# Layer 0 routing: the inverse standard deviations move from GpSimd's power to ScalarE and VectorE

## The edit

GpSimd's power is taken out. VectorE copies the bits of variance + epsilon, read as an integer, into a float tile. ScalarE takes the exponential of that number with a scale and a bias, which is a first guess of the inverse square root. VectorE then takes two Newton steps, six operations, each waiting for the one before. ScalarE's operation is put between the softmax exponentials and the scaling of the values; VectorE's steps stand where it had only waited for GpSimd, ahead of the shifts. The wait of the variances for the previous deviations is gone.

```diff
--- before.py
+++ after.py
@@ -101,6 +101,15 @@
...
+LOG_SLACK = 0.0860713
+GUESS_SCALE = -0.5 * float(np.log(2.0)) / 2.0 ** 23
+GUESS_SHIFT = 0.5 * float(np.log(2.0)) * (127.0 - LOG_SLACK / 2)
+NEAR = 1.5 * (0.25 * float(np.log(2.0)) * LOG_SLACK) ** 2
 
 
 def positions():
@@ -371,7 +380,10 @@
             return ctx.enter_context(nc.sbuf_tensor(name, shape, dt))
         filler0 = sb("filler0", [P, ROW0])
         causal = sb("causal", [P, P])
-        power = sb("power", [P, 2, QUAD])
+        bits = sb("bits_t", [P, 2, QUAD])
+        guess = sb("guess_t", [P, 2, QUAD])
+        near, off = sb("near_t", [P, 2, QUAD]), sb("off_t", [P, 2, QUAD])
+        shift_of = sb("shift_of", [P, 1])
         warm = sb("warm", [P, 1])
         xidx = sb("xidx", [P, TILES], I32)
         wq, wk, wv = sb("wq", [P, D]), sb("wk", [P, D]), sb("wv", [P, D])
@@ -453,7 +465,7 @@
         pT, pQK, pV, pL, pR, pG, pC = ps[0], ps[1], [ps[2], ps[3]], ps[4], ps[5], ps[6], ps[7]
         PLACES = SUPER * CLASSES
         ROUTE_B, ROUTE_C = 23, 4
-        s = sems("a_const a_made a_fill a_dests a_steps a_st a_mv a_ve a_rstd a_shift a_xn a_pT a_xT a_pQ a_pK a_pV a_qT a_kT "
+        s = sems("a_const a_made a_fill a_dests a_steps a_st a_mv a_ve a_bits a_guess a_newton a_rstd a_shift a_xn a_pT a_xT a_pQ a_pK a_pV a_qT a_kT "
                  "a_pL a_max a_prob a_den a_rsum a_vs a_pR a_h a_st1 a_mv1 a_xn1 a_pT1 a_x1T a_pG a_logit "
                  "r_worth r_spread r_a r_less r_exp r_b r_chosen r_fresh r_carry r_low r_high r_tags r_counted r_c r_slots t_step "
                  "t_table t_seam t_reached t_source",
@@ -521,17 +533,6 @@
                     nc.gpsimd.indirect_dma_start(
                         out=H[:, i, :], out_offset=None, in_=A["L0_tok_w"],
                         in_offset=bass.IndirectOffsetOnAxis(ap=xidx[:, i:i + 1], axis=0)).then_inc(got[n % 8], 16)
-
-            def deviations(n):
-
-                both = sets(n)
-                pool.wait_ge(s["a_ve"], made_at(n))
-                if n >= 3:
-                    pool.wait_ge(s["a_xn"], done(n - 3))
-                if n >= 7:
-                    pool.wait_ge(s["a_xn1"], done(n - 7))
-                nc.gpsimd.tensor_tensor(rstds[:, (n + 1) % 4, both], ve[:, both], power[:, both],
-                                        ALU.pow).then_inc(s["a_rstd"], 1)
 
             def scatter(n, part):
 
@@ -590,7 +591,7 @@
             nc.gpsimd.memset(causal[:], 0.0)
             nc.gpsimd.memset(ones[:], 1.0)
             nc.gpsimd.memset(before[:], 1.0)
-            nc.gpsimd.memset(power[:], -0.5).then_inc(s["a_made"], 1)
+            nc.gpsimd.memset(shift_of[:], GUESS_SHIFT).then_inc(s["a_made"], 1)
             pool.wait_ge(s["a_made"], 1)
             nc.gpsimd.affine_select(out=ident[:], in_=ident[:], compare_op=ALU.not_equal, fill=1.0, base=0,
                                     pattern=[[-1, P]], channel_multiplier=1)
@@ -602,13 +603,10 @@
             fetch(0)
             fetch(1)
 
-            deviations(-1)
             more = {0: (2, 3), 1: (4,), 2: (5,), 3: (6, 7), 4: (8, 9), 5: (10, 11), 6: (12, 13), 7: (14,), 8: (15,)}
             for n in range(0, N + 8):
                 if 0 <= n - 8:
                     scatter(n - 8, range(0, QUAD // 2))
-                if n < N + 3:
-                    deviations(n)
                 for m in more.get(n, ()):
                     fetch(m)
                 if n == 1:
@@ -696,11 +694,20 @@
                 reuse(act, s["a_pG"], n, 2)
                 nc.scalar.copy(x1T[:, n % 2, :], pT[:]).then_inc(s["a_x1T"], 1)
 
+            def guessed(n):
+
+                both = sets(n)
+                act.wait_ge(s["a_bits"], made_at(n))
+                nc.scalar.activation(guess[:, both], bits[:, both], ACT.Exp, bias=shift_of[:, 0:1],
+                                     scale=GUESS_SCALE).then_inc(s["a_guess"], 1)
+
             def exponentials(u):
 
                 act.wait_ge(s["r_less"], done(u))
                 nc.scalar.activation(prob[:], work[:], ACT.Exp).then_inc(s["r_exp"], 1)
 
+            act.wait_ge(s["a_made"], 1)
+            guessed(-1)
             for n in range(0, N + 6):
                 if 0 <= n - 1 < N:
                     normalised(n - 1)
@@ -713,6 +720,9 @@
                     exponentials((n - 5) // QUADS)
                 if 0 <= n - 2 < N:
                     probabilities(n - 2)
+                if n < N + 3:
+                    guessed(n)
+                if 0 <= n - 2 < N:
                     values(n - 2)
                 if 0 <= n - 1 < N:
                     keys(n - 1)
@@ -753,9 +763,29 @@
                     dve.wait_ge(s["a_mv"], done(n + 1))
                 if n - 3 >= 0:
                     dve.wait_ge(s["a_mv1"], done(n - 3))
-                if n >= 0:
-                    dve.wait_ge(s["a_rstd"], made_at(n - 1))
                 V.tensor_scalar_add(ve[:, both], moments[:, (n + 1) % 4, both, :, 1], EPS).then_inc(s["a_ve"], 1)
+                dve.wait_ge(s["a_ve"], made_at(n))
+                V.tensor_copy(bits[:, both], ve[:, both].bitcast(I32)).then_inc(s["a_bits"], 1)
+
+            def deviations(n):
+
+                def step(ins, k):
+                    ins.then_inc(s["a_newton"], 1)
+                    dve.wait_ge(s["a_newton"], (n + 1) * 5 + k)
+
+                r, both = (n + 1) % 4, sets(n)
+                v, y, z, w = ve[:, both], guess[:, both], near[:, both], off[:, both]
+                dve.wait_ge(s["a_guess"], made_at(n))
+                step(V.tensor_tensor(z, v, y, ALU.mult), 1)
+                step(V.scalar_tensor_tensor(w, z, -0.5 * (1.0 + NEAR / 2), y, ALU.mult, ALU.mult), 2)
+                step(V.scalar_tensor_tensor(y, w, 1.5 * (1.0 + NEAR / 2), y, ALU.add, ALU.mult), 3)
+                step(V.tensor_tensor(z, v, y, ALU.mult), 4)
+                step(V.scalar_tensor_tensor(w, z, -0.5, y, ALU.mult, ALU.mult), 5)
+                if n >= 3:
+                    dve.wait_ge(s["a_xn"], done(n - 3))
+                if n >= 7:
+                    dve.wait_ge(s["a_xn1"], done(n - 7))
+                V.scalar_tensor_tensor(rstds[:, r, both], w, 1.5, y, ALU.add, ALU.mult).then_inc(s["a_rstd"], 1)
 
             def shifted_by(n):
 
@@ -992,6 +1022,7 @@
                 if QUADS <= m and opens:
                     weighed(m // QUADS - 1)
                 if n < N + 3:
+                    deviations(n)
                     shifted_by(n)
             planned()
             seams()
```

## What the kernel has to compute

```python
def _layernorm(x, axis=-1, eps=1e-05):
    m = jnp.mean(x, axis=axis, keepdims=True)
    v = jnp.var(x, axis=axis, keepdims=True)
    return (x - m) / jnp.sqrt(v + eps)
...
h = _L0_tok_ref(x, L0_tok_w)                                    # gather from a table of 50257 rows
h = h + _L0_attn_ref(_layernorm(h, axis=-1), ...)               # 64 blocks of 128 x 128, causal
h = h + _L0_ffn_ref(_layernorm(h, axis=-1), ...)                # top 2 of 4 groups, top 2 of 4 experts in each
h = h + _L1_attn_ref(_layernorm(h, axis=-1), ...)
h = h + _L1_ffn_ref(_layernorm(h, axis=-1), ...)
```

## Where the time went without the edit

| what | value |
|---|---|
| median of three runs | 1949.28 us |
| the profiled execution, its own time | 1948.68 us |
| its span | 1947.0 us |
| PE busy, whole span | 1644.1 us (84%) |
| DVE busy, whole span | 1055.3 us (54%) |
| ACT busy, whole span | 912.5 us (47%) |
| POOL busy, whole span | 955.0 us (49%) |
| mean granted TensorE clock | 0.906 |

### Profiler output for the unedited kernel

The page is one execution under the profiler, slowest core; times in us unless marked ns, Lnnn a source line. Parts: engine busy times, 40 slices in busy tenths (PEclk is TensorE's granted clock), DMA queues, the critical chain, the costliest instruction groups (busy, mean ns, idle before and its releaser), DMA issues. The chain is left out here.

```text
span 1947.0 us, 45009 instructions
## 1 busy us (share of the span) xinstructions
PE 1644.1 (84%) x13854; PEld 1425.5 (73%) x13854; DVE 1055.3 (54%) x3384; ACT 912.5 (47%) x1864; POOL 955.0 (49%) x988
## 2 busy tenths in 40 slices
PE   5888608999999999999999598999766449999990
PEld 3555408999999999999999364666665338888870
DVE  2577774555555555555553593888588702222214
ACT  4766404444444444444443285666544324444430
POOL 7887773333333455333336452333177735555450
PEclk9988758999999999999999798999766569999995
DMA  3333212221112222121211384333311027666638
GB/s 108 108 110 114 67 57 54 59 58 51 52 51 64 57 66 65 51 65 50 53 39 40 114 282 174 105 100 105 113 53 37 14 55 199 183 166 163 178 103 263
DMA packets 202679, 187.27 MB, mean 96 GB/s; under 512 B 26839, under 2 KB 169189, under 8 KB 200530
## 3 DMA queue, kind: packets, MB, share of 16 engines
q1 hardware_dynamic: 163728, 129.48, 23.6%
q0 software_dynamic: 30128, 46.52, 8.1%
q10 hardware_dynamic: 8594, 8.40, 1.3%
HBM read 114.39 MB, written 78.99 MB: 99 GB/s over the span
## 5 line engine op out<-in xcount | busy, mean ns | idle before, releaser
L1248 POOL DMA_INDIRECT YT<-e_y_t,e_place x131 | 132.6, 1012 | 385.3 <-DVE e_y_t L1418 371.6
L1320 PE MATMUL ps<-w,e_g_t 128*128 (+1 forms) x2256 | 300.4, 276 | 0.0
L1349 ACT ACTIVATE e_gate_t<-ps 128x512 f32<-128x512 f32 x282 | 168.4, 597 | 273.2 <-PE ps L1289 271.6
L1289 PE MATMUL ps<-e_xT,e_w1s 128*128 128x128 f32 x2096 | 278.8, 276 | 0.4 <-ACT e_xT L1356 0.4
L1296 PE MATMUL ps<-e_xT,e_w3s 128*128 128x128 f32 x2096 | 278.0, 276 | 0.0
L1320 PEld LDWEIGHTS ps<-w,e_g_t 128*128 128x128 f32 x2256 | 274.4, 192 | 2.4 <-issue 1.0
L1289 PEld LDWEIGHTS ps<-e_xT,e_w1s 128*128 128x128 f32 x2096 | 256.9, 193 | 0.6 <-ACT e_xT L1356 0.6
L1296 PEld LDWEIGHTS ps<-e_xT,e_w3s 128*128 128x128 f32 x2096 | 256.4, 193 | 0.0
L2399 POOL DMA_INDIRECT YT<-i_y_t,i_place x160 | 155.4, 971 | 172.6 <-DVE i_y_t L2457 87.4
L1404 DVE TENSOR_TENSOR e_g_t<-e_gate_t,ps 128x512 f32<-128x512 f32 x282 | 193.6, 686 | 45.1 <-PE ps L1296 40.5
L2423 ACT ACTIVATE i_h_t<-ps,i_b_t 128x320 f32<-128x320 f32 x256 | 131.8, 527 | 179.2 <-PE ps L2489 177.8
(11 more groups left out here) (313 smaller groups left out, 2828.4 us busy)
## 6 DMA issues: line engine op xcount, KB each, us to landing
i_w<-in_L_ffn_W SPq DMA_DIRECT2D x64, 512.0 KB, 5.1
f_bd<-BD SPq DMA_DIRECT2D x128, 128.0 KB, 2.6
BD<-d_pos SPq DMA_DIRECT2D x15, 1024.0 KB, 4.9
w<-in_L_ffn_W SPq DMA_DIRECT2D x48, 256.0 KB
XS<-filler SPq DMA_DIRECT2D x32, 325.0 KB
i_x<-XS SPq DMA_DIRECT2D x64, 130.0 KB
YT<-filler SPq DMA_DIRECT2D x32, 256.0 KB
d_got<-YT SPq DMA_DIRECT2D x16, 512.0 KB, 6.0
```

Source lines behind the costliest of these rows:

```text
L1248: nc.gpsimd.indirect_dma_start(out=YT0, out_offset=bass.IndirectOffsetOnAxis(ap=place[:, n % RING:n % RING + 1], axis=0), in_=y[:, n % RIN ...
L1289: last = nc.tensor.matmul(p1[p][:, bass.ts(c, P)], of, xT[:, n % 2, :], start=True, stop=True)
L1320: last = nc.tensor.matmul(py[v % 3][:, 0:D], g[:, p, c, :], w2[:, e, c, :].rearrange("p o d -> p (o d)"), start=(c == 0), stop=(c == CH - 1))
L1349: nc.scalar.activation(gate[:, p], p1[p][:], ACT.Silu).then_inc(s["e_gate"], 1)
```

## Forecast, written ahead of the run

GpSimd's one queue, with 20 powers of 28.5 us, was taken to bound the stage. Choice-round steps +10, GpSimd no longer last -10 and VectorE's ended waits -8 summed to -8 us: 1941 us, range 1931 to 1951 us.

## On the chip

New time over old: 1.0033, so close to no change.

The changed kernel takes 1956.05 us, median of 7 runs (1954.93 to 1957.69), against 1949.47 us for the kernel before beside it. The ratio is 1.0033, 95% interval [1.0021, 1.0045]: slower by 6.6 us, where 1941 us was forecast. The profiled execution took 1955.15 us, with a span of 1953.5 us.

A forecast was written before the change was run, and what follows sets the result against it.

The forecast's parts named there:

- steps in the choice rounds ahead of the sixth super's shares: VectorE's loop: the added copy and six operations cost 1.4 us in each of seven top-two choice rounds, losing 10 us.
- early rounds no longer waiting for the power: VectorE's loop: of 21.1 us waiting for GpSimd's power in 8 waits, 8 us credited as gain, the rest largely hidden.
- GpSimd no longer last, powers out of its tail: Stage end: GpSimd catches up, VectorE ends it at 281.3 instead of 289.0 us; with 2 us landing hidden, about 10 us gained.
- ScalarE's exponential, the first guess, falls where ScalarE waits anyway: ScalarE's part of the loop: the exponential falls in its wait for the denominators and costs nothing.
- The way to the other side that was named: VectorE's loop: Newton steps in every round's path, 28 us against 18 us gains, 1959 us; slower by over 0.3%: chance 0.10.

## Afterwards

### Why the prediction was wrong

The kernel was forecast 8 us faster, at 1941 us in a range of 1931 to 1951 us, and came out 6.6 us slower. Some words first: in a pipelined loop of rounds, every second round from round 6 on also chooses each row's two best experts (a choice round). The rows of eight tiles chosen together are a super. VectorE writes a super's shares, then GpSimd scatters it with 16 indirect transfers.

The main cause: the seven small VectorE operations that replace GpSimd's power (one copy of the bits, six of the Newton steps) lie in the loop's critical path in every choice round, and the power that they replace had lain in it next to nowhere. With all of it taken out but one small VectorE operation, and no power, the kernel took 1945.8 us against 1945.7 us before, and the next stage began 1.6 us earlier: 28.5 us of GpSimd's busy time were worth 1.6 us of the stage. With the second Newton step left out in the choice rounds alone the next stage began 4.2 to 4.7 us earlier than in the two traces of the changed kernel (299.94 against 304.11 and 304.63 us). With the same step left out in the other rounds alone it began no earlier (304.83 us). The totals of these two, measured beside each other, were 1949.9 and 1955.3 us. The mean distance of two choice rounds follows the count of added VectorE operations in a choice round: 27.04 us with none, 27.24 us with one, 27.68 us with four and 28.38 us with seven, 0.16 to 0.20 us for each. No run left out the copy of the bits or ScalarE's guess alone, so their part in this is told by the count only.

The sum as measured, up to the start of the next stage, from the traces of the two kernels:

| term | predicted | measured |
|---|---|---|
| steps in the choice rounds ahead of the sixth super's shares | +10 us (seven rounds) | +8.1 us (10.3 less the start; 6.7 of it between the shifts of rounds 6 and 16) |
| a later start | none | +2.2 us |
| early rounds no longer waiting for the power | -8 us | 0 |
| GpSimd no longer last, powers out of its tail | -10 us | -2.0 us |
| sum | -8 us | +8.3 us |

Point by point:

- That the added operations cost about 0.2 us each with their semaphore, 1.4 us a round, and count in the rounds with the choice, was right. The distance of two choice rounds grew by 1.34 us, from 27.04 to 28.38 us. Six of the seven rounds counted, as the seventh comes behind the sixth super's shares. The Trainium skill, "VectorE: DVE Perf Modes", in its section on the fixed extra latency of SBUF-source operations, gives (N + 151) cycles at 0.96 GHz for a float32 addition of two tensors, checked there at 512 and 2048 columns. Carried over to 8 columns that is an estimate of 0.166 us. The trace agrees, with 0.165 us for the last Newton operation.
- That GpSimd would catch up and then have only the last super's 16 scatters left, so that VectorE would end the stage and 10 us be gained, was the step that failed most. It does catch up: it waits 48.5 us for VectorE in seven waits. But it had nearly caught up before: its first scatter of the sixth super was released by VectorE's shares then too, at 224.78 us. And the shares of the last three supers are written only in the last 35 us of the loop and its drain (the sixth at 234.7 us in the changed kernel), faster than GpSimd's 1.29 us a scatter can take them. So 48 scatters, 61.75 us, stand behind the sixth super's shares, and GpSimd ends the stage as before. The 7.7 us to VectorE's own end and the 2 us of landing never came. What came is that the time from those shares to the end of the last scatter went from 64.6 to 62.65 us, a gain of 2 us. Both kernels end a nearly fixed tail after the sixth super's shares, so apart from those 2 us all that mattered was when VectorE wrote them.
- That 8 of VectorE's 21.1 us of waiting for the power would be gained was wrong; the 8 us were not worked out from any row. Seven of the eight waits ended before 67 us, in the early rounds, and TensorE did not wait for them: its query products of quads 1 to 5 kept distances of 10 to 11 us, the same in both kernels to 0.4 us (48.18, 59.23 and 70.28 us before, 50.70, 61.75 and 72.80 us after). Nor did these waits pass into ScalarE's 22.2 us of waiting for shifts, as had been read. That was six waits, all from 106 us on, in rounds in which VectorE had not waited for the power at all. A wait of an engine ahead of the one that sets the pace had been read as time of the stage.
- That ScalarE's exponential, the first guess, falls where ScalarE waits anyway held in the loop but not at the start. In the loop ScalarE still waits behind it for the denominators in all 16 rounds (5.7 us in all, 8.4 us before), and the time of the added VectorE operations leaves nothing for it in the 1.34 us. At the start its place is ahead of the first normalisation, and there it waits 3.27 us for the variances of the next quad. With that one guess moved behind the first normalisation the next stage began 1.7 to 2.2 us earlier than in the two traces of the changed kernel. The kernel took 1953.7 us, against 1955.6 us as changed, a difference that is not clear of the noise.
- The way to the other side that was named, the steps in the path of all 20 rounds, would have given 1959 us. That is nearer to the result, but for a reason that the runs refute: in the rounds without the choice the steps cost nothing measurable.

The Trainium skill, "Perfetto Trace Analysis", in its sections on identifying the most-contended engine and on the strategy after it, takes the engine with the highest occupancy first, and says to look at the gaps and semaphores within the regime. It judges TensorE by other measures. Among GpSimd, VectorE and ScalarE the highest occupancy before was GpSimd's, 162.0 us of the 209 us from 16 to 225 us, against 128.9 and 131.8 us. The measurement decides against going by that rank here: taking those 28.5 us of powers from GpSimd, with one small VectorE operation in their place, gave no gain in the total (ratio 0.9994 [0.9985, 1.0004]). Its second half, the gaps and what ends them, leads to the shares that GpSimd waits for.

The stage lost 8.3 us and the whole kernel 6.5 us of span. The last weight load of the first layer's experts is still 8.0 us late (1079.6 and 1087.6 us), GpSimd's first subtraction of the maxima in the second layer's attention 7.1 us (1209.2 and 1216.3 us) and the first issue of a scatter of the second layer's routing 6.4 us (1407.9 and 1414.3 us). No run isolated where these 2 us come from, and that stays open. So does the spread between sets of runs: the changed kernel was 6.6 us above the kernel before in one and 9.3 us in another, with overlapping intervals of the ratio (1.0021 to 1.0045 and 1.0028 to 1.0062).

### What to carry to other kernels

Work moved off a full queue gains only if that queue's end depends on its own length. Find the last input that the queue waits for and count what stands behind it (here 48 transfers); if that tail is fixed, only the time of that input matters, and whoever computes it must not be given the moved work. A dependent chain of tiny operations is cheap in a round with slack and costs its full length in a round without, so look at each kind of round apart. And in an in-order engine the first round deserves its own look, since an operation that hides in the steady state can stand in front of everything there.

### What the runs showed of the hardware that was not expected

A lead of TensorE at the start was partly taken back by its clock. In the kernel without powers and Newton steps the first query product began 1.4 us earlier than before (16.29 against 17.71 us) and the lead was 2.2 us at quad 4 (57.06 against 59.23 us). These are its stretches of 6 us (us, busy us of PE, PEld, DVE, ACT and POOL with instructions, then the granted clock, the DMA's busy share and GB/s):

```profile
54.00:60.00 6.00, 4.76 (x21) 2.90 (x21) 3.30 (x19) 4.10 (x12) 4.52 (x5) 0.78 0.60 186
60.00:66.00 6.00, 6.00 (x29) 3.94 (x28) 0.86 (x4) 3.59 (x13) 4.48 (x6) 0.94 0.17 49
```

The granted clock was 0.78 and 0.94 of full speed, a mix of the levels of 2.4 and 1.2 GHz, in stretches where the kernel before had 1.00. It fell after 41 us at full clock (from 16 to 57 us) in which TensorE had been busy for 35.5 us, and one quad later the lead was 0.5 us. As an estimate from these figures, the clock took 0.22 and 0.06 of 6 us, 1.7 us, and the loss of lead was 1.7 us too.

The kernel with only the guess of round 0 moved did the same. It led the changed kernel by 2.35 us at quad 4 (59.40 against 61.75 us) and by 0.7 us at quad 5, with a granted clock of 0.72 from 60 to 66 us against 1.00, again 1.7 us. There the loss was not for good: at the next stage the lead was 1.7 us. The changed kernel had falls of its own later, 0.86 from 84 to 108 us for one. The kernel before had its own as well, 0.91 and 0.81, from 66 to 78 us. The mean over the whole execution is 0.906 in it and in the kernel without powers and Newton steps.
